# A delta-rule stage that normalises straight from PSUM, in token order

### What does this kernel compute?

```python
q = l2norm((x @ Wq).reshape(Bb, Tt, H, K)) / np.sqrt(K)
k = l2norm((x @ Wk).reshape(Bb, Tt, H, K))       # x * rsqrt(sum(x*x) + 1e-6)
v = (x @ Wv).reshape(Bb, Tt, H, K)
beta = jax.nn.sigmoid(x @ Wb)
decay = -jnp.exp(A_log)[None, None, :] * jax.nn.softplus(x @ Wa + dt_bias)
v = v * beta_h
k_beta = k * beta_h
g = jnp.cumsum(decay...)                          # within chunks of 64 tokens
...                                               # delta rule over the chunks
```

### What was edited?

Logits: `tokt` goes. L873's matmuls read `hpack` in token order, each bank holding 512 consecutive tokens, and VectorE's transposes read the four banks with a stride instead, so that `gd` is as before. All four transposes wait for all four matmuls.

Projections: `pr` and the copies go. Each quarter of positions fills four whole banks, banks 0 to 3 and 4 to 7 in turn, a position in every 128 words. Quarter 1 waits for the transposes (its banks held the logits), quarters 2 and 3 for VectorE to release quarters 0 and 1. ScalarE only squares, a quarter at a time, with the gate chain first.

VectorE: `queries(c)` now holds reciprocal, keys, queries and values, the last three read straight from PSUM; the values' product releases the banks (`g_used`). It follows `norms(c)` quarter by quarter, with the gate chain between quarters 0 and 1. GpSimd keeps the two products of the scaled keys. The output-gate matmuls wait for the release of quarter 3, the key copies to PSUM for that of quarter 2.

```diff
-        tokt = hpack.rearrange("p (n t) -> p t n", t=CH)
+        def col(c, o):
+            b = 4 * (c % 2)
+            return PS[:, b:b + 4, :].rearrange("p b (t c) -> p (b t) c", t=4)[:, :, o:o + LD]\
+                .rearrange("p t (h d) -> p t h d", h=LH)
...
-                e.matmul(PS[:, 4 + c, :], Wba..., tokt[:, quarter(c), :], start=True, stop=True)\
+                e.matmul(PS[:, 4 + c, :], Wba..., hpack[:, c * SEG:(c + 1) * SEG], start=True, stop=True)\
             for i in range(NG):
-                if i >= 4:
-                    e.wait_ge(g_pr, i - 3)
-                    e.wait_ge(g_sq, i - 3)
+                c, k = divmod(i, 4)
+                if i == 4:
+                    e.wait_ge(g_gd, NQ)
+                if c >= 2 and k == 0:
+                    e.wait_ge(g_used, c - 1)
...
-                        m = e.matmul(PS[32 * j:32 * j + 32, i % 4, s * QW:(s + 1) * QW], tok[:, :, t],
+                        m = e.matmul(PS[32 * j:32 * j + 32, 4 * (c % 2) + k, s * P:s * P + QW], tok[:, :, 4 * i + s],
...
-            e.wait_ge(g_gd, NQ)
+            e.wait_ge(g_used, NQ)
...
-                e.activation(pr[:, 4 * i:4 * i + 4, :], t4, ACT.Copy).then_inc(g_pr, 1)
+            e.wait_ge(g_gd, NQ)
+            ...                       # sigmoid, absolute value, exponentials
+            squares(0)
+            root(0)
+            ...                       # logarithm
+            squares(1)
+            ...                       # two exponentials
+            root(1)
+            squares(2)
+            root(2)
+            squares(3)
             root(NQ - 1)
...
             def keys(c):
-                e.wait_ge(g_rec, c + 1)
-                e.tensor_tensor(h4(kn)[:, quarter(c)], col(pr, LD)[:, quarter(c)], per_head(rs[:, quarter(c), 4:8], ...
...
                 e.reciprocal(rs[:, quarter(c), :], ss[:, quarter(c), :]).then_inc(g_rec, 1)
                 e.wait_ge(g_rec, c + 1)
-                e.wait_ge(g_pr, quarter_in(c))
-                e.tensor_tensor(h4(qn)[:, quarter(c)], col(pr, 0)[:, quarter(c)],
-                                per_head(rs[:, quarter(c), 0:4], t=CH // NQ), ALU.mult).then_inc(g_qn, 1)
-            def values(c):
+                e.tensor_tensor(h4(kn)[:, quarter(c)], col(c, LD), per_head(rs[:, quarter(c), 4:8], ...
+                e.tensor_tensor(h4(qn)[:, quarter(c)], col(c, 0), per_head(rs[:, quarter(c), 0:4], ...
                 e.wait_ge(gate_act, A_BETA)
-                e.tensor_tensor(bb[:, quarter(c), :, 0:DH], col(pr, 2 * LD)[:, quarter(c)], ...
+                e.tensor_tensor(bb[:, quarter(c), :, 0:DH], col(c, 2 * LD), ... .then_inc(g_used, 1)
...
+            e.wait_ge(g_d, NQ)
+            rows_ = PS[:, 4:8, :].rearrange("p b (n t) -> p t (b n)", t=CH)
             for c in range(NQ):
-                e.wait_ge(g_d, c + 1)
-                e.transpose(gd[:, quarter(c), :].rearrange("p t c -> p (t c)"), PS[:, 4 + c, :]).then_inc(g_gd, 1)
+                e.transpose(gd[:, quarter(c), :], rows_[:, quarter(c), :]).then_inc(g_gd, 1)
```

More of the change, by code:

```diff
@@ L151, in program @@
         pr_ = take(CH * QW + 512)
-        pr = pr_[:, 0:CH * QW].rearrange("p (t c) -> p t c", t=CH)
         ovl = take(CH * (3 * LD + LH * 2 * DH))
@@ L224, in program @@
         f_cb = [sem(f"f_cb{tb}") for tb in range(2, NQ)]
-        g_p, g_pr, g_sq, g_ss, g_eps, g_root, g_rec, g_kn, g_qn, g_ready = (
-            sem("g_" + n) for n in ("p", "pr", "sq", "ss", "eps", "root", "rec", "kn", "qn", "ready"))
-        g_ones, g_kba, g_bbv, g_bbk = (sem("g_" + n) for n in ("ones", "kba", "bbv", "bbk"))
+        g_p, g_used, g_sq, g_ss, g_eps, g_root, g_rec, g_kn, g_qn, g_ready = (
+            sem("g_" + n) for n in ("p", "used", "sq", "ss", "eps", "root", "rec", "kn", "qn", "ready"))
+        g_ones, g_kba, g_bbk = (sem("g_" + n) for n in ("ones", "kba", "bbk"))
         gate_act, gate_dve = sem("gate_act"), sem("gate_dve")
@@ L857, in program @@
         quarter_in = lambda c: (c + 1) * NG // NQ
-        def col(ap, o):
-            return ap[:, :, o:o + LD].rearrange("p t (h d) -> p t h d", h=LH)
+        def col(c, o):
+            b = 4 * (c % 2)
+            return PS[:, b:b + 4, :].rearrange("p b (t c) -> p (b t) c", t=4)[:, :, o:o + LD]\
+                .rearrange("p t (h d) -> p t h d", h=LH)
         def per_head(ap, n=DH, t=CH):
@@ L872, in delta_pe @@
             for c in range(NQ):
-                e.matmul(PS[:, 4 + c, :], Wba.rearrange("p j c -> p (j c)"), tokt[:, quarter(c), :], start=True, stop=True)\
+                e.matmul(PS[:, 4 + c, :], Wba.rearrange("p j c -> p (j c)"), hpack[:, c * SEG:(c + 1) * SEG], start=True, stop=True)\
                  .then_inc(g_d, 1)
             for i in range(NG):
-                if i >= 4:
-                    e.wait_ge(g_pr, i - 3)
-                    e.wait_ge(g_sq, i - 3)
+                c, k = divmod(i, 4)
[3 more added lines that the diff above has]
+                    e.wait_ge(g_used, c - 1)
                 for s in range(4):
-                    t = 4 * i + s
                     for j in range(4):
-                        m = e.matmul(PS[32 * j:32 * j + 32, i % 4, s * QW:(s + 1) * QW], tok[:, :, t],
+                        m = e.matmul(PS[32 * j:32 * j + 32, 4 * (c % 2) + k, s * P:s * P + QW], tok[:, :, 4 * i + s],
                                      w("L1W")[:, j * PW:j * PW + QW], start=True, stop=True, skip_group_check=True)
                 m.then_inc(g_p, 1)
-            e.wait_ge(g_gd, NQ)
+            e.wait_ge(g_used, NQ)
+            for q in range(NQ):
+                if q == 3:            e.wait_ge(g_gd, NQ)
             for q in range(NQ):
@@ new lines, in squares @@
+            def squares(c):
+                for k in range(4):
+                    i = 4 * c + k
+                    e.wait_ge(g_p, i + 1)
+                    e.activation(Zs[:, 4 * i:4 * i + 4, :], PS[:, 4 * (c % 2) + k, :].rearrange("p (t c) -> p t c", t=4)[:, :, 0:2 * LD],
+                                 ACT.Square).then_inc(g_sq, 1)
+            e.wait_ge(g_gd, NQ)
+            e.activation(beta, gd[:, :, 0:LH], ACT.Sigmoid).then_inc(gate_act, 1)
+            e.wait_ge(gate_dve, V_DZ)
@@ new lines, in delta_act @@
+            e.activation(da, dz, ACT.Abs).then_inc(gate_act, 1)
+            e.activation(eA, w("Alog"), ACT.Exp).then_inc(gate_act, 1)
+            e.wait_ge(gate_act, A_ABS)
+            e.activation(da, da, ACT.Exp, scale=-1.0).then_inc(gate_act, 1)
+            squares(0)
+            root(0)
+            e.wait_ge(gate_dve, V_EX1)
+            e.activation(da, da, ACT.Ln).then_inc(gate_act, 1)
+            squares(1)
+            e.wait_ge(gate_dve, V_DEC)
+            e.activation(alp, dec, ACT.Exp).then_inc(gate_act, 1)
@@ L990, in delta_act @@
+            e.wait_ge(gate_dve, V_GC)
+            e.activation(eg, gc, ACT.Exp).then_inc(gate_act, 1)
+            root(1)
+            squares(2)
+            root(2)
+            squares(3)
             root(NQ - 1)
@@ L996, in keys_to_psum @@
                 else:
-                    e.wait_ge(g_pr, NG)
+                    e.wait_ge(g_used, 3)
                 e.activation(PS[:, c % 2, :], kba[:, quarter(c), :].rearrange("p t c -> p (t c)"), ACT.Copy).then_inc(g_kP, 1)
@@ L1004, in ninth @@
                 if t % (CH // NQ) == 0:
-                    e.wait_ge(g_bbv, t // (CH // NQ) + 1)
+                    e.wait_ge(g_used, t // (CH // NQ) + 1)
                     e.wait_ge(g_bbk, t // (CH // NQ) + 1)
@@ L1076, in keys @@
             def keys(c):
-                e.wait_ge(g_rec, c + 1)
-                e.tensor_tensor(h4(kn)[:, quarter(c)], col(pr, LD)[:, quarter(c)], per_head(rs[:, quarter(c), 4:8], n=DH, t=CH // NQ),
-                                ALU.mult).then_inc(g_kn, 1)
                 e.wait_ge(g_kn, c + 1)
@@ L1167, in queries @@
                 e.wait_ge(g_rec, c + 1)
-                e.wait_ge(g_pr, quarter_in(c))
-                e.tensor_tensor(h4(qn)[:, quarter(c)], col(pr, 0)[:, quarter(c)],
-                                per_head(rs[:, quarter(c), 0:4], t=CH // NQ), ALU.mult).then_inc(g_qn, 1)
-            def values(c):
+                e.tensor_tensor(h4(kn)[:, quarter(c)], col(c, LD), per_head(rs[:, quarter(c), 4:8], t=CH // NQ), ALU.mult)\
+                 .then_inc(g_kn, 1)
+                e.tensor_tensor(h4(qn)[:, quarter(c)], col(c, 0), per_head(rs[:, quarter(c), 0:4], t=CH // NQ), ALU.mult)\
+                 .then_inc(g_qn, 1)
                 e.wait_ge(gate_act, A_BETA)
-                e.tensor_tensor(bb[:, quarter(c), :, 0:DH], col(pr, 2 * LD)[:, quarter(c)],
-                                per_head(beta[:, quarter(c), :], t=CH // NQ), ALU.mult).then_inc(g_bbv, 1)
+                e.tensor_tensor(bb[:, quarter(c), :, 0:DH], col(c, 2 * LD), per_head(beta[:, quarter(c), :], t=CH // NQ), ALU.mult)\
+                 .then_inc(g_used, 1)
```

(13 more changed lines are left out.)

### Where does the old version spend its time?

One profiled execution on the slowest core, in us unless ns is written; L12 is line 12 of the kernel. 1 busy time (PEld: TensorE's weight loads), 2 busy tenths in 40 slices (PEclk: granted clock), 3 DMA queues, 4 the chain that ended last, 5 costly groups with the idle time before them and its releaser, 6 DMA issues.

```text
span 970.7 us, 21668 instructions
## 1 busy us (share of the span) xinstructions
PE 683.4 (70%) x9090; PEld 486.3 (50%) x9090; DVE 654.1 (67%) x1259; ACT 387.8 (40%) x920; POOL 229.3 (24%) x216
## 2 busy tenths in 40 slices
PE   3899999899999999999998779987300000000586
PEld 2677777567766667666666645555200000000574
DVE  6367776256666566665552773255999999999766
ACT  2655656433232333233303311128565455444034
POOL 6300000100000000000002000310777878787410
PEclk9999999999999999999979779998755555555567
DMA  4100000000000000000000004000000000000001
GB/s 178 22 5 12 13 14 7 7 2 1 5 11 2 1 13 2 2 2 2 2 2 2 2 0 88 1 1 2 1 0 0 0 1 0 0 0 0 1 1 44
DMA packets 8065, 10.97 MB, mean 11 GB/s; under 512 B 1296, under 2 KB 5648, under 8 KB 7840
## 3 DMA queue, kind: packets, MB, share of 16 engines
q1 hardware_dynamic: 7968, 9.60, 3.8%
HBM read 6.41 MB, written 1.08 MB: 8 GB/s over the span
## 4 chain that ended last, share of the span: by engine, by line
PE 56%; DVE 22%; issue 13%; POOL 4%; ACT 4%; DMA 0%; DVEq 0%; SPq 0%; POOLq 0%; ACTq 0%
PE PS L564 8%; PE PS L540 7%; PE PS L439 5%; PE PS L345 4%; PE PS L357 4%; PE PS L333 3%; PE PS L556 3%; PE PS L526 3%; PE PS L687 2%; DVE arena L620 2%; PE PS L325 2%; PE PS L446 2%; PE PS L700 2%; DVE arena L1237 1%; DVE arena L1245 1%
## 5 line engine op out<-in xcount | busy, mean ns | idle before, releaser
L620 DVE TENSOR_TENSOR arena<-PS,C 128x512 f32<-128x512 f32 x160 | 105.6, 686 | 100.7 <-PE PS L540 100.6
L900 PE MATMUL PS<-arena 64*64 64x8 f32 x112 | 8.4, 256 | 196.6 <-DVE arena L1289 192.7
L1013 ACT ACTIVATE arena<-arena 128x128 f32<-128x128 f32 x256 | 81.8, 390 | 95.9 <-DVE arena L1245 95.9
L900 PEld LDWEIGHTS PS<-arena 64*64 64x64 f32 x112 | 7.1, 213 | 199.4 <-DVE arena L1257 194.2
L540 PE MATMUL PS<-arena 64*64 64x512 f32 x640 | 89.7, 631 | 7.9 <-DVE arena L620 7.9
L564 PE MATMUL PS<-arena 128*64 128x18 f32 x2560 | 88.7, 211 | 0.0
L564 PEld LDWEIGHTS PS<-arena 128*64 128x64 f32 x2560 | 85.4, 141 | 0.5
L1102 POOL TENSOR_TENSOR arena<-arena 128x1024 f32<-128x1024 f32 x32 | 75.1, 2348 | 41.2 <-DVE arena L1245 41.2
L1518 POOL TENSOR_TENSOR arena<-arena 128x512 f32<-128x512 f32 x4 | 5.0, 1268 | 337.7 <-PE PS L564 337.7
L470 ACT ACTIVATE arena<-PS 128x512 f32<-128x512 f32 (+1 forms) x48 | 23.5, 524 | 137.8 <-PE PS L441 85.5
L389 DVE TENSOR_REDUCE arena<-PS 128x4 f32<-128x512 f32 x64 | 43.9, 686 | 30.5 <-PE PS L333 30.5
(11 more groups left out here) (253 smaller groups left out, 1517.2 us busy)
## 6 DMA issues: line engine op xcount, KB each, us to landing
W<-wpack SPq DMA_DIRECT2D x1, 2532.5 KB, 10.6
arena<-arena SPq DMA_DIRECT2D x128, 16.0 KB
arena<-carry_in SPq DMA_DIRECT2D x4, 512.0 KB, 7.9
X<-x SPq DMA_DIRECT2D x4, 256.0 KB, 3.7
out<-X SPq DMA_DIRECT2D x4, 256.0 KB, 2.3
C<-cpack SPq DMA_DIRECT2D x1, 529.0 KB, 6.3
wk<-wkT SPq DMA_DIRECT2D x1, 64.0 KB, 10.5
wv<-wvT SPq DMA_DIRECT2D x1, 64.0 KB, 11.2
```

Source lines behind the costliest of these rows:

```text
L620: e.tensor_tensor(AT[n % 4].rearrange("p (h t) -> p h t", h=8), PS[:, n % 2, :].rearrange("p (h t) -> p h t", h=8), tri.to_broadcast([P, 8 ...
L1013: e.activation(Ra[:, cols], Rs[(t - 1) % 4][:, cols], ACT.Copy, scale=alp[:, t, h:h + 1]).then_inc(l_Ra, 1)
```

### How long did it take before?

| | us |
|---|---|
| median of three runs (977.09 to 977.79) | 977.53 |
| the profiled execution, in all | 973.23 |
| its span | 970.7 |
| TensorE busy in the span | 683.4 (70%) |
| VectorE busy | 654.1 (67%) |
| ScalarE busy | 387.8 (40%) |
| GpSimd busy | 229.3 (24%) |
| mean granted TensorE clock | 0.844 |

### What was predicted before the run?

The prediction took the chain up to step 0 of the recurrence as the bound, with upper-clock TensorE bursts holding other engines. Its terms put step 0 6.4 us earlier: 977.5 − 6.4 = 971.1 us, range 968.0 to 977.0.

### Did it help?

The edit saved 1.1% of the run time.

The changed kernel takes 966.78 us (median of four runs, 962.64 to 969.81), the kernel before beside it 977.66: a ratio of 0.9886, with a 95% interval of 0.9861 to 0.991. The direction and the mechanism were right, the size was not.

What follows compares the result with a forecast made beforehand.

Steps and rivals of the forecast that it cites:

- Logits: Logit matmuls (L873) in token order: eight at 0.43 us, 3.44 us in all, ending at 655.1 instead of 658.6.
- Transposes: VectorE's logit transposes: first held 4.1 us by a burst, three more 2.1 together, 0.4 for the stride, ending at 661.6.
- Gates: Gate chain after the transposes: dz and sigmoid stand through quarter 1's 4.1 us burst, to 665.7; "plus 1" at 668.0.
- Quarter 0: First quarter's squares, sum, roots, reciprocal and three products after the gates, from 668.0 to its release at 674.3.
- Quarter 1: Softplus, decay and scans 2.27 us, then sum, two products, reciprocal and three products: from 674.3 to 681.8.
- Products from PSUM: VectorE's keys, queries and values products read from PSUM: 0.69 us each, against a worst row of 1.56.
- the middle of two cases: Quarter 3's burst at the lower clock gives step 0 at 692.2, gain 8.1; upper, 695.6, gain 4.7; 6.4 taken.
- I carry the difference over: Last step: the traced execution's difference to the 977.53 us median carried over, making 977.5 − 6.4 = 971.1 us.
- a clock that stays up: Clock does not fall between quarters 1 and 2, so quarter 2's burst holds VectorE: gain 0.6, 976.9 us; chance 0.13.
- the slow strided transposes: Three strided transposes lie bare on the path; at 4.0 us each the kernel would take 980.6 us; chance 0.05.
- No burst holds anyone: The layout change removes the collisions, so holds at first transpose and dz vanish: gain 15.1, 962.4 us; chance 0.03.
- A second chain that takes the gain: Table loads or gate matmuls absorb what the change saves, leaving no change in time; chance 0.03.

Runs made afterwards that it cites:

- packed_weights: Changed kernel with the small projections loading 32 neighbouring tokens as weights instead of every 64th (results are of other tokens): 960.15 us, ratio 0.9819 to the kernel before.
- cold_burst: Changed kernel with first burst and transposes delayed some 14 us behind the logits, so both start at the lower TensorE clock: burst 4.9 us, four transposes 2.9 us.
- sbuf_sources: Changed kernel with ScalarE's copies to SBUF restored and VectorE scaling keys, queries and values from them: 974.08 us, ratio 0.9979 to the kernel before.
- after_again: Changed kernel run again unaltered, in a second series with a second trace: 967.79 us, ratio 0.9907 to the kernel before.
- strided_logits: Changed kernel with logit matmuls reading with a stride again and transposes without, still waiting for all four matmuls: 973.05 us, ratio 0.9953 to the kernel before.

### Why was the prediction wrong, point by point?

- **What bounds the stage, and that a burst at the upper clock holds the others:** right, and now shown rather than read off (packed_weights, cold_burst). The rule of the Trainium skill that was weighed there ("SBUF — State Buffer", "Who interferes with whom", that ScalarE and TensorE wait for no one) does not hold for these bursts: 3.1 us against 0.42 for the same sigmoid.
- **Logits:** 3.44 expected, 3.53 on the chain.
- **Transposes:** 6.5 us from the logits to the last one (its parts, 659.2 + 2.1 + 0.4, make 661.7, not 661.6), 5.6 measured. The 0.4 us for the stride was not due, and the hold was priced too high: the longest of them took 3.46 us, not 4.1.
- **Gates:** 6.4 us to the "plus 1", measured from 668.13 to 674.12, 6.0. The burst was taken to hold dz and the sigmoid to its end; it let them go after 3.0 and 3.1, and the absolute value behind the sigmoid then stood 1.1 us to that end, where the sum had it behind the burst.
- **Quarter 0:** 6.3 us to the release, 5.9 measured; ScalarE's four squares overlap. **Quarter 1:** 7.5, measured 7.35.
- **Products from PSUM:** 0.69 taken, 0.67 to 0.69 measured in eleven of twelve and 0.76 in the one that stood beside quarter 3's burst (1.27 there in the second trace, above the 1 us named as a sign of being wrong), and sbuf_sources shows that the other bound, 1.56, was real.
- **The clock:** quarter 2 at the lower level, as forecast. For quarter 3 the middle of two cases (10.4 and 13.8) was taken, 12.1 us from quarter 1's release to step 0; 11.0 and 11.2 were measured in two traces, since the clock was up for only part of that burst, which held quarter 2's sum for 1.5 us.

Together these terms were 2.8 us too dear: 42.3 us of preparation forecast, 39.5 on the chain (658.96 to 698.45). That is the step that failed first, a mis-sized sum: 1.1 us is the middle case for quarter 3, about 1 us the holds of the first transpose and of the sigmoid, which had been set at the whole length of a burst, 0.4 the stride. With the 9.2 us that the stage gained, the forecast would have been 968.5 us, inside the range.

The other step that failed is the last one, "I carry the difference over". It took the time outside the stage as fixed. It is not: ahead of the logits it runs from 651.5 to 658.8 us with the granted clock, and single executions of the kernel before ran from 970.85 to 981.02 us over all series. The second series, whose 0.9907 is 9.1 us, is what the stage explains; the 10.9 of the first is that and 1.7 us of luck. So 2.0 us, or 0.2%, was also a little small for what four runs can tell (the first interval is 2.4 us to either side), and the low end of the range, which has nothing for this spread, should have lain about that much lower.

The rivals: a clock that stays up did not happen; the slow strided transposes did not exist. "No burst holds anyone" was not true of this change, but it is true of the weights side by side. A second chain that takes the gain did not show either: the recurrence, beside whose start the gate matmuls now run, is at most 0.4 us longer.

### What carries over to other kernels?

A matmul whose weights are read with a stride can cost more on the other engines than on TensorE: look for instructions of any engine that end together with a burst, and pay for the layout once, where the data is stored. A VectorE operand left in PSUM keeps it clear of GpSimd, which by the trace was worth more here (up to 3.8 us) than the copies it saved (1.1 on the path). When a change gains about what the granted clock can move a single execution by, compare stages of several traces, not one total.

### What did the hardware show that was not expected?

- A burst of strided weight loads holds VectorE, ScalarE and GpSimd at granted clock 1.00 and lets them pass at 0.50, so that a lower TensorE clock made the other engines faster: four transposes took 2.9 us at 0.50 and 5.6 at 1.00. GpSimd, in the changed kernel, beside quarter 3's burst, which began at the upper level, and after it (in packed_weights every such product takes 1.07 or 1.08):

```profile
687.62 2.51 POOL L1089 TENSOR_TENSOR arena<-arena 128x512 f32<-128x512 f32 x1
...
693.64 1.08 POOL L1089 TENSOR_TENSOR arena<-arena 128x512 f32<-128x512 f32 x1
```

- The hold is not total: dz, 0.43 us alone, came through after 3.0 us of a burst of 4.2 (3.0, 3.4 and 3.9 in the traces of after_again, sbuf_sources and strided_logits).
- VectorE transposes from PSUM with a stride of 64 words cost 0.67 to 0.72 us against 0.72 without it, and ScalarE's stores that read PSUM so and write runs of eight words cost 0.60, as without.
